# FFN sine argument: integer whole turns from ScalarE, the rest of a turn by VectorE, the phase as the sine's bias

## The chip, the cores and the metric

The kernel runs on one NeuronCore of a Trainium2 chip. It is one program for the five engines: TensorE (PE in the profile, its weight loads PEld), VectorE (DVE), ScalarE (ACT), GpSimd (POOL) and SyncE (SP, which issues most DMAs). Each engine works through its own list of instructions in order; semaphores tie the lists together. The metric is the device time of one execution in microseconds.

## The reference, cut to what matters

The input x has 8 batches of 1024 rows of 256 numbers. The block is adaLN: layer norm, scale and shift from a condition vector; linear attention with 16 heads; a gated residual; layer norm, scale and shift again; a feed-forward network (FFN) of width 1024; a gated residual. The change is in the FFN's transform of the hidden layer:

```
hidden = x @ W1 + b1
imag = w_imag * sin(theta + hidden * 0.1)
quantum_phase = cos(theta) * w_real + sin(theta) * w_imag
q = hidden + quantum_phase * imag * 0.1
act = relu(q)
out = act @ W2 + b2
```

The phases theta are drawn with a spread of some hundreds of radians, so the kernel brings the sine's argument back into half a turn on each side of zero before ScalarE evaluates it.

## The kernel before, in words

The rows are taken in 16 groups of 512 (`GROUPS`; two per batch, `g` = 0 and 1). Every stage is written in transposed form where the FFN needs it: features on the 128 partitions, the 512 rows of a group along the free axis. All FFN and projection products are made of three passes (high x high, high x low, low x high parts of the operands), written by `passes`, lines 1025 to 1027.

The FFN of a group goes in 8 steps `f` (`FC`), each for 128 of the 1024 hidden features. The counter `c` numbers the steps through the whole program, 128 in all. One step runs so:

- PE `ffn_up` (6 matmuls of 512 columns) fills the PSUM bank `U[f % 2]`. It first waits until `add_sine` of step c-2 has read that bank (semaphore `t_s`).
- ACT `turns` (L553) writes y = hidden * 0.1 / 2pi + constant to `wk[f % 4]`, which is the sine's argument in turns.
- DVE `whole_turns` (L865) rounds y to a whole number by adding and subtracting `ROUND`, into `nt[f % 2]`.
- POOL `fraction` (L413) subtracts: `wk = wk - nt`.
- ACT `sine` (L559) takes the sine of `wk` in place.
- DVE `add_sine` (L871) computes `wk = wk * gcoef + U`, and with that the U bank is free.
- POOL `add_bias` (L418) adds b1, ACT `act_high` (L566) writes relu(wk) rounded to `a_hi`, DVE `act_low` (L877) the rest to `a_lo`.
- PE `ffn_down` (12 matmuls of 256 columns) of step c-3 adds to the PSUM banks `Y`.

Everything else is woven between these steps by hand, in the function `window(b, g, do_a, do_b, do_kv)`, which each engine has in its own version: the same `if f == ...` lines in another order. A window is one group's 8 FFN steps. Between them run, for the group four ahead (`H`), its layer norm (DVE `stats_a`, `apply_a`), transposes, the QKV projection (PE `project`) and the key and value sums; for the next group (`J`), the attention's output, its residual, layer norm (DVE `stats_b`, `apply_b` into `xn_b`, with POOL `rstd_b` between) and transposes (PE `transpose_h`, L1126). In the windows of g = 0 the next batch's key-value matrix is also masked (DVE `read_kv`, L803 into `kvm`) and turned (PE `turn_kv`, L1080 and L1082). The last windows leave parts of this out, as no further group is there to prepare; the very last has the FFN steps alone.

On each engine the order is fixed, so an instruction also waits for all that stands before it in its own list. On POOL `fraction(c)` stands ahead of `add_bias(c-1)`; on DVE `add_sine(c-1)`, `whole_turns(c)`, `act_low(c-2)` follow each other; on ACT `turns(c)`, `act_high(c-2)`, `sine(c)`.

Of the kernel before, what the change touches and what calls it, by code (L numbers as in the profile page):

```python
# [13 lines left out]
P = 128  # L14
# [17 lines left out]
TURN_LO = TURN - TURN_HI  # L32
ROUND = 1.5 * 2 ** 23
CONSTS = 7
# [4 lines left out]
def adaln_block(nc, x, Wq, bq, Wk, bk, Wv, bv, Wo, bo, W1, b1, theta, w_re, w_im, W2, b2, c, wmod, out):  # L39
# [24 lines left out]
    with ctx:  # L64
# [19 lines left out]

        CW = 2 * FC + 2 * DC
        cst = sb("cst", [P, BATCH, CW])
        cur_f = sb("cur_f", [P, 2, 2 * FC])
        cur_a = sb("cur_a", [P, 2, DC])
# [63 lines left out]
        g8, neg8, mag8, go8 = wk[0:BATCH, 0, :], wk[0:BATCH, 1, :], wk[0:BATCH, 2, :], wk[0:BATCH, 3, 0:2 * D]  # L152
        qk8 = nt[0:BATCH, 0, :]
        b2f = qp[0:2, 0:2, :].rearrange("p t d -> p (t d)")
        c8, th_rows = nt[0:BATCH, 1, 0:D], nt[0:4 * FC, 1, D:D + P]
# [9 lines left out]
        def sem(name):  # L165
# [31 lines left out]

        curf_s, f1_mm, y_s, kr_s, fr_s, sn_s, t_s, tb_s, ahi_s, alo_s, f2_mm = (
            sem(n) for n in ("curf_s", "f1_mm", "y_s", "kr_s", "fr_s", "sn_s", "t_s", "tb_s", "ahi_s", "alo_s", "f2_mm"))
        z_s, y_out = sem("z_s"), sem("y_out")  # L200
# [144 lines left out]
        def _(gp):  # L345
# [63 lines left out]

            def fraction(c, f):  # L410

                gp.wait_ge(kr_s, c + 1)
                gp.tensor_tensor(wk[:, f % 4, :], wk[:, f % 4, :], nt[:, f % 2, :], ALU.subtract).then_inc(fr_s, 1)  # L413

            def add_bias(c, g, f):
# [27 lines left out]
            def window(b, g, do_a, do_b, do_kv):  # L443
# [5 lines left out]
                for f in range(FC):  # L449
                    c = C + f  # L450
                    if f == 3 and not first:
                        residual(G - 1, *((b, 0) if g else (b - 1, 1)))
                    fraction(c, f)
                    if f == 3 + late and do_b:
                        rstd_b(J)
                    if f == 1 and do_kv:
                        add_exp_k(H - 1)
                    if f > 0:
                        add_bias(c - 1, g, f - 1)
                    elif not first:  # L460
                        add_bias(c - 1, 1 - g, FC - 1)
                    if f == 7 and do_b and do_next(b, g):
                        q_scale(J + 1, b + 1, g)
                    if f == 0 and do_a:
                        rstd_a(H)
                    if f == 5 and do_b and do_next(b, g):
                        q_times_ksum(J + 1, b + 1, g)
                    if f == 4 and do_kv:
                        add_exp_q(H - 1, b + LEAD - 1 if g == 0 else b + LEAD, 1 - g)
# [7 lines left out]
        def _(act):  # L477
# [68 lines left out]
            def turns(c, G, g, f):  # L546

                act.wait_ge(f1_mm, c + 1)
                if f == 0:
                    act.wait_ge(curf_s, G + 1)  # L550
                if not (isinstance(c, int) and c < 4):
                    act.wait_ge(alo_s, c - 3)
                act.activation(wk[:, f % 4, :], U[f % 2][:, :], ACT.Identity, scale=0.1 / TURN,  # L553
                               bias=cur_f[:, g, f:f + 1]).then_inc(y_s, 1)

            def sine(c, f):

                act.wait_ge(fr_s, c + 1)
                act.activation(wk[:, f % 4, :], wk[:, f % 4, :], ACT.Sin, scale=SIN_SCALE).then_inc(sn_s, 1)  # L559

# [40 lines left out]
            def window(b, g, do_a, do_b, do_kv):  # L601
# [4 lines left out]
                for f in range(FC):  # L606
# [27 lines left out]
                    if f == 4 + late and do_b:  # L634
                        h2_high(J, 0, 1 - g)
                        h2_high(J, 1, 1 - g)
                    sine(c, f)
                    if f == 5 and g == 0 and not is_last(b):
# [8 lines left out]
        def _(dve):  # L647
# [45 lines left out]
            def modulation():  # L693
# [5 lines left out]
                for i, j in enumerate((1, 3)):  # L699
                    link(dve.tensor_scalar(cst[:, :, 2 * FC + i * DC:2 * FC + (i + 1) * DC].rearrange("p b k -> p k b"),  # L700
                                           modT[:, j, :, :], 1.0, None, ALU.add))
# [37 lines left out]
            def ffn_bias():  # L739
# [7 lines left out]
                                              in1=th[:, 6, :].unsqueeze(1).broadcast_to([P, BATCH, FC]),  # L747
                                              op0=ALU.mult, op1=ALU.add))


            def scale_a(b, g):

                dve.tensor_copy(cur_a[:, g, :], cst[:, b, 2 * FC:2 * FC + DC]).then_inc(cura_s, 1)

# [77 lines left out]
            def stats_b(J, pair, b, g):  # L832

                if pair == 0:
                    dve.tensor_copy(cur_b[:, g, :], cst[:, b, 2 * FC + DC:CW]).then_inc(curb_s, 1)
                stand_wait(dve, held, x1_s, 2 * J + pair + 1)
# [22 lines left out]

            def whole_turns(c, f):  # L860

                dve.wait_ge(y_s, c + 1)
                if not (isinstance(c, int) and c < 2):
                    dve.wait_ge(fr_s, c - 1)
                dve.tensor_scalar(nt[:, f % 2, :], wk[:, f % 4, :], ROUND, ROUND, ALU.add,  # L865
                                  ALU.subtract).then_inc(kr_s, 1)

# [24 lines left out]
            def take_constants(b, g):  # L892

                dve.tensor_copy(cur_f[:, g, :], cst[:, b, 0:2 * FC]).then_inc(curf_s, 1)

# [63 lines left out]
            def window(b, g, do_a, do_b, do_kv):  # L959
# [7 lines left out]
                for f in range(FC):  # L967
# [12 lines left out]
                    if not (first and f == 0):  # L980
                        add_sine(c - 1, (f - 1) % FC)
                    whole_turns(c, f)
                    if not (first and f < 2):
# [345 lines left out]
```

## Time and profile before

| | |
|---|---|
| median of 3 runs | 858.53 us (858.46 to 861.45) |
| the profiled execution, first to last instruction | 858.4 us |
| granted TensorE clock, mean | 0.964 of full |
| PE busy | 762.5 us (89%) |
| weight loads (PEld) busy | 619.7 us (72%) |
| DVE busy | 640.7 us (75%) |
| POOL busy | 557.5 us (65%) |
| ACT busy | 422.1 us (49%) |
| DMA | 29 GB/s over the span |

The profiled execution carries no time apart from its span. Busy time is an average over stages: about 104 us of set-up and the first groups' projections, 12 full windows to about 696 us, and four thinner ones. Idle time of an engine is put down to the instruction that released it, so a row such as "PE ... <- DVE xn_b" says how long PE stood still and for what. PE's ends are modelled: matmuls overlap, and their starts tell more than their lengths.

### The profile page before, as it was taken

To read this page: it belongs to the slowest core of one execution; us is meant where nothing else is said; L and a number is where in the kernel's file an instruction comes from. 1 tells how busy PE (TensorE), PEld (TensorE's weight loads), DVE (VectorE), ACT (ScalarE), POOL (GpSimd) and SP (SyncE) were. 2 spreads that over 40 slices of the span, in tenths; PEclk is the share of its full clock that TensorE was granted. 3 is DMA by queue.
4 is the path that set the end of the run, shared out by engine and by line. 5 is a ranking of instruction groups with operands and counts; after the bars stand their busy time and mean duration, and the time that the engine had idled before them with its cause. 6 is when DMAs were issued, how large, how long until landed. Compare 5 with 4: busy or idle time off the path is not lost. (4 is left out here: it accounts for less than half of the span.)

```text
span 858.4 us, 13453 instructions
## 1 busy us (share of the span) xinstructions
PE 762.5 (89%) x4267; PEld 619.7 (72%) x4267; DVE 640.7 (75%) x1231; ACT 422.1 (49%) x682; POOL 557.5 (65%) x579
## 2 busy tenths in 40 slices
PE   6999698999798998989889997989989888888884
PEld 4767476877677876877768776877868777776764
DVE  4846775887969787697969788697868958676653
ACT  1434363656346464645536464454646553444442
POOL 2134365686667786576757776577856866778574
PEclk9989998999999998999999998999999999999999
DMA  4340000000200001000200002000000000000000
GB/s 174 120 150 13 0 1 1 13 26 1 81 7 32 1 15 64 12 25 0 80 0 12 25 0 80 12 25 0 31 0 12 24 1 32 2 24 7 25 26 24
DMA packets 9908, 25.26 MB, mean 29 GB/s; under 512 B 1026, under 2 KB 6222, under 8 KB 8852
## 3 DMA queue, kind: packets, MB, share of 16 engines
q1 hardware_dynamic: 9740, 24.81, 8.0%
q8 instruction: 17, 0.28, 0.1%
q14 instruction: 15, 0.12, 0.0%
q10 hardware_dynamic: 136, 0.05, 0.0%
HBM read 16.38 MB, written 8.48 MB: 29 GB/s over the span
## 5 line engine op out<-in xcount | busy, mean ns | idle before, releaser
L413 POOL TENSOR_TENSOR wk<-wk,nt 128x512 f32<-128x512 f32 x128 | 199.1, 1556 | 167.7 <-DVE nt L865 167.7
L559 ACT ACTIVATE wk<-wk 128x512 f32<-128x512 f32 x128 | 80.8, 631 | 161.7 <-POOL wk L413 161.6
L1025 PE MATMUL Y<-w_hi,a_hi 128*128 128x256 f32 x512 | 150.0, 293 | 6.7 <-DVE a_lo L877 6.7
L877 DVE SCALAR_TENSOR_TENSOR a_lo<-wk,a_hi 128x512 fp32r<-128x512 f32 x128 | 134.2, 1048 | 23.8 <-ACT a_hi L566 21.8
L871 DVE SCALAR_TENSOR_TENSOR wk<-wk,gcoef,U 128x512 f32<-128x512 f32 x128 | 94.2, 736 | 67.1 <-ACT wk L559 66.8
L1026 PE MATMUL Y<-w_lo,a_hi 128*128 128x256 f32 x512 | 143.1, 279 | 0.0
L1027 PE MATMUL Y<-w_hi,a_lo 128*128 128x256 f32 x512 | 142.8, 279 | 0.0
L1025 PE MATMUL U<-h_hi,w_hi 128*128 128x512 f32 x256 | 112.7, 440 | 12.2 <-DVE wk L871 10.1
L553 ACT ACTIVATE wk<-U,cur_f 128x512 f32<-128x512 f32 x128 | 86.9, 679 | 60.9 <-PE U L1027 60.9
L1025 PEld LDWEIGHTS Y<-w_hi,a_hi 128*128 128x128 f32 x512 | 96.9, 189 | 18.0 <-DVE a_lo L877 8.8
L865 DVE TENSOR_SCALAR nt<-wk 128x512 f32<-128x512 f32 x128 | 67.2, 525 | 51.7 <-ACT wk L553 51.6
L1027 PE MATMUL U<-h_hi,w_lo 128*128 128x512 f32 x256 | 103.8, 405 | 0.0
L1026 PE MATMUL U<-h_lo,w_hi 128*128 128x512 f32 x256 | 103.5, 404 | 0.0
L1026 PEld LDWEIGHTS Y<-w_lo,a_hi 128*128 128x128 f32 x512 | 96.8, 189 | 3.1
L1027 PEld LDWEIGHTS Y<-w_hi,a_lo 128*128 128x128 f32 x512 | 97.1, 190 | 0.0
L418 POOL TENSOR_SCALAR wk<-wk,cur_f 128x512 f32<-128x512 f32 x128 | 95.7, 747 | 0.9 <-DVE wk L871 0.9
L566 ACT ACTIVATE a_hi<-wk 128x512 fp32r<-128x512 f32 x128 | 79.7, 622 | 19.9 <-POOL wk L418 19.8
L507 ACT ACTIVATE er<-Q 128x512 f32<-128x512 f32 x64 | 38.1, 599 | 101.8 <-PE Q L1055 79.1
L388 POOL TENSOR_TENSOR kf<-kf,er 128x512 f32<-128x512 f32 x32 | 48.0, 1514 | 47.9 <-ACT er L513 47.4
L1025 PEld LDWEIGHTS U<-h_hi,w_hi 128*128 128x128 f32 x256 | 50.0, 195 | 21.9 <-DVE wk L871 10.4
L235 POOL TENSOR_TENSOR qp<-q_ring,kvT_ks 128x256 f32<-128x256 f32 x60 | 49.2, 851 | 17.2 <-ACT kvT_ks L532 11.1
L1027 PEld LDWEIGHTS U<-h_hi,w_lo 128*128 128x128 f32 x256 | 49.9, 195 | 11.8
(184 smaller groups left out, 1631.4 us busy)
## 6 DMA issues: line engine op xcount, KB each, us to landing
xr<-in_L_attn_x SPq DMA_DIRECT2D x8, 1024.0 KB, 5.2
out<-xr SPq DMA_DIRECT2D x16, 512.0 KB, 2.6
stage<-in_L_ffn_W SPq DMA_DIRECT2D x2, 1024.0 KB, 5.3
q_ring<-in_L_wmod SPq DMA_DIRECT2D x1, 1536.0 KB, 6.2
ga_b<-full_rows SPq DMA_DIRECT2D x8, 128.0 KB, 2.7
bv_b<-full_rows SPq DMA_DIRECT2D x8, 128.0 KB, 3.0
gb_b<-full_rows SPq DMA_DIRECT2D x8, 128.0 KB, 2.9
stage<-in_L_attn_Wq SPq DMA_DIRECT2D x1, 256.0 KB, 9.2
```

The costliest lines, as they stand in the source:

```text
L235: eng.tensor_tensor(qp[:, t, :], q_ring[:, b % 2, g * TPG + t, :], kvT_ks[:, D:2 * D], ALU.mult).then_inc(q_mul, 1)
L413: gp.tensor_tensor(wk[:, f % 4, :], wk[:, f % 4, :], nt[:, f % 2, :], ALU.subtract).then_inc(fr_s, 1)
L418: gp.tensor_scalar(wk[:, f % 4, :], wk[:, f % 4, :], 1.0, cur_f[:, g, FC + f:FC + f + 1], ALU.mult, ALU.add).then_inc(tb_s, 1)
L553: act.activation(wk[:, f % 4, :], U[f % 2][:, :], ACT.Identity, scale=0.1 / TURN, bias=cur_f[:, g, f:f + 1]).then_inc(y_s, 1)
L559: act.activation(wk[:, f % 4, :], wk[:, f % 4, :], ACT.Sin, scale=SIN_SCALE).then_inc(sn_s, 1)
L566: act.activation(a_hi[:, f % 2, :], wk[:, f % 4, :], ACT.Relu).then_inc(ahi_s, 1)
L865: dve.tensor_scalar(nt[:, f % 2, :], wk[:, f % 4, :], ROUND, ROUND, ALU.add, ALU.subtract).then_inc(kr_s, 1)
L871: dve.scalar_tensor_tensor(out=wk[:, f % 4, :], in0=wk[:, f % 4, :], scalar=gcoef[:, f:f + 1], in1=U[f % 2][:, :], op0=ALU.mult, op1=ALU.a ...
L877: dve.scalar_tensor_tensor(out=a_lo[:, f % 2, :], in0=wk[:, f % 4, :], scalar=0.0, in1=a_hi[:, f % 2, :].bitcast(F32), op0=ALU.max, op1=AL ...
L1025: pe.matmul(out, a[0], b[0], start=first, stop=False)
L1026: pe.matmul(out, a[0], b[1], start=False, stop=False)
L1027: return pe.matmul(out, a[1], b[0], start=False, stop=last)
```

## The change

ACT now writes the argument in turns straight to an integer tile (`turns_i`, the tile `nt` seen as int32), which makes whole turns of it. DVE then computes, from the PSUM bank itself, `wk = U * 0.1 / 2pi - turns_i`, in one instruction (`part_turn`). The constant part of the argument is not in this difference; it comes back as the bias of the sine on ACT, for which the constants' tile gets a third block (`cst`, `cur_f`: 24 columns in place of 16, with one more small DVE instruction in the set-up). POOL's `fraction` goes, and with it the semaphore `y_s`. ACT's wait ahead of the first instruction was for `act_low` of step c-4 (`alo_s`, as the tile `wk` was overwritten); now it is for `part_turn` of step c-2 (`fr_s`, as `nt` has two buffers).

```diff
-ROUND = 1.5 * 2 ** 23
...
+        turns_i = nt[:, :, :].bitcast(I32)
...
-            def fraction(c, f):
-
-                gp.wait_ge(kr_s, c + 1)
-                gp.tensor_tensor(wk[:, f % 4, :], wk[:, f % 4, :], nt[:, f % 2, :], ALU.subtract).then_inc(fr_s, 1)
...
-                    fraction(c, f)
...
-                if not (isinstance(c, int) and c < 4):
-                    act.wait_ge(alo_s, c - 3)
-                act.activation(wk[:, f % 4, :], U[f % 2][:, :], ACT.Identity, scale=0.1 / TURN,
-                               bias=cur_f[:, g, f:f + 1]).then_inc(y_s, 1)
-
-            def sine(c, f):
+                if not (isinstance(c, int) and c < 2):
+                    act.wait_ge(fr_s, c - 1)
+                act.activation(turns_i[:, f % 2, :], U[f % 2][:, :], ACT.Identity, scale=0.1 / TURN,
+                               bias=cur_f[:, g, f:f + 1]).then_inc(kr_s, 1)
+
+            def sine(c, g, f):
 
                 act.wait_ge(fr_s, c + 1)
-                act.activation(wk[:, f % 4, :], wk[:, f % 4, :], ACT.Sin, scale=SIN_SCALE).then_inc(sn_s, 1)
+                act.activation(wk[:, f % 4, :], wk[:, f % 4, :], ACT.Sin, scale=SIN_SCALE,
+                               bias=cur_f[:, g, 2 * FC + f:2 * FC + f + 1]).then_inc(sn_s, 1)
...
+                link(dve.tensor_scalar(cst[:, :, 2 * FC:3 * FC], cst[:, :, 0:FC], SIN_SCALE, None, ALU.mult))
...
-            def whole_turns(c, f):
-
-                dve.wait_ge(y_s, c + 1)
-                if not (isinstance(c, int) and c < 2):
-                    dve.wait_ge(fr_s, c - 1)
-                dve.tensor_scalar(nt[:, f % 2, :], wk[:, f % 4, :], ROUND, ROUND, ALU.add,
-                                  ALU.subtract).then_inc(kr_s, 1)
+            def part_turn(c, f):
+
+                dve.wait_ge(kr_s, c + 1)
+                dve.scalar_tensor_tensor(out=wk[:, f % 4, :], in0=U[f % 2][:, :], scalar=0.1 / TURN,
+                                         in1=turns_i[:, f % 2, :], op0=ALU.mult, op1=ALU.subtract).then_inc(fr_s, 1)
...
-                    whole_turns(c, f)
+                    part_turn(c, f)
```

On POOL this is what stands in a row from step f = 4 to the end of a window with g = 0 before (L413 is `fraction`, L418 `add_bias`, L396, L235 and L241 work of the attention):

```order
69 L413 TENSOR_TENSOR wk<-wk,nt 128x512
70 L418 TENSOR_SCALAR wk<-wk,cur_f 128x512
71 L396 TENSOR_TENSOR q_ring<-q_ring,er 128x512 x2
72 L413 TENSOR_TENSOR wk<-wk,nt 128x512
73 L418 TENSOR_SCALAR wk<-wk,cur_f 128x512
74 L235 TENSOR_TENSOR qp<-q_ring,kvT_ks 128x256 x4
```

and the same piece of the changed kernel, where L413 is the line number of `add_bias` (ISA rows are waits against a register):

```order
89 L413 TENSOR_SCALAR wk<-wk,cur_f 128x512
90 L396 ISA
91 L396 TENSOR_TENSOR q_ring<-q_ring,er 128x512
92 L396 ISA
93 L396 TENSOR_TENSOR q_ring<-q_ring,er 128x512
94 L223 ISA
95 L413 TENSOR_SCALAR wk<-wk,cur_f 128x512
```

The two-input subtraction is gone from every step, and `add_bias` follows on the other work at once. On DVE, at step f = 2 of a window, this stood in a row before (`add_sine`, `whole_turns`, `act_low`, then the gate and the residual):

```order
185 L871 SCALAR_TENSOR_TENSOR wk<-wk,gcoef,U 128x512
186 L865 TENSOR_SCALAR nt<-wk 128x512
187 L877 SCALAR_TENSOR_TENSOR a_lo<-wk,a_hi 128x512
188 L888 TENSOR_TENSOR zv<-Y,gb_b 128x512 x2
189 L829 TENSOR_TENSOR xr<-V,xr 128x512
```

and stands now:

```order
186 L865 SCALAR_TENSOR_TENSOR wk<-wk,gcoef,U 128x512
187 L859 SCALAR_TENSOR_TENSOR wk<-U,nt 128x512
188 L871 SCALAR_TENSOR_TENSOR a_lo<-wk,a_hi 128x512
189 L882 TENSOR_TENSOR zv<-Y,gb_b 128x512 x2
190 L825 TENSOR_TENSOR xr<-V,xr 128x512
```

The places are the same; the one-input instruction on SBUF has become a two-input one with an operand in PSUM.

## Rows read from the trace of the kernel before

**Rows 1.** The page, part 1: busy time and share of each engine.

```profile
PE 762.5 (89%) x4267; PEld 619.7 (72%) x4267; DVE 640.7 (75%) x1231; ACT 422.1 (49%) x682; POOL 557.5 (65%) x579
```

**Rows 2.** Stretches, one window each: PE, PEld, DVE, ACT, POOL busy, clock, DMA.

```profile
299.90:354.10 54.20, 48.48 (x268) 39.49 (x267) 40.83 (x80) 26.52 (x43) 35.45 (x37) 0.94 0.09 32
399.90:452.30 52.40, 46.68 (x268) 38.09 (x267) 41.49 (x80) 26.64 (x43) 35.52 (x37) 0.97 0.08 33
452.30:498.10 45.80, 43.60 (x258) 36.13 (x257) 38.13 (x70) 26.16 (x42) 34.45 (x36) 1.00 0.05 17
...
814.40:858.40 44.00, 28.49 (x177) 23.95 (x175) 19.80 (x31) 15.71 (x27) 27.16 (x27) 0.97 0.06 24
```

**Rows 3.** Waits of the program: who waited, for whom: us, times, longest.

```profile
ACT wk L559 <- POOL wk L413: 161.6, 100, 3.8
...
PE Q L1126 <- DVE xn_b L849: 26.3, 15, 2.8
...
PE KV L1080 <- DVE kvm L803: 13.4, 7, 2.2
...
PE U L1025 <- DVE wk L871: 10.1, 11, 1.6
...
PE Y L1025 <- DVE a_lo L877: 6.7, 6, 2.5
PE Y L1153 <- DVE zv L888: 6.7, 12, 0.7
...
PE Q L1102 <- POOL qp L241: 4.4, 5, 0.9
```

**Rows 4.** Timeline of PE in a full window: start, length, instruction.

```profile
400.94 0.28 PE L1025 MATMUL Y<-w_hi,a_hi 128*128 128x256 f32 x1
401.06 0.28 PE L1026 MATMUL Y<-w_lo,a_hi 128*128 128x256 f32 x1
```

**Rows 5.** The page, part 5: count, busy us, mean ns, idle before.

```profile
L413 POOL TENSOR_TENSOR wk<-wk,nt 128x512 f32<-128x512 f32 x128 | 199.1, 1556 | 167.7 <-DVE nt L865 167.7
L559 ACT ACTIVATE wk<-wk 128x512 f32<-128x512 f32 x128 | 80.8, 631 | 161.7 <-POOL wk L413 161.6
...
L877 DVE SCALAR_TENSOR_TENSOR a_lo<-wk,a_hi 128x512 fp32r<-128x512 f32 x128 | 134.2, 1048 | 23.8 <-ACT a_hi L566 21.8
L871 DVE SCALAR_TENSOR_TENSOR wk<-wk,gcoef,U 128x512 f32<-128x512 f32 x128 | 94.2, 736 | 67.1 <-ACT wk L559 66.8
...
L553 ACT ACTIVATE wk<-U,cur_f 128x512 f32<-128x512 f32 x128 | 86.9, 679 | 60.9 <-PE U L1027 60.9
L865 DVE TENSOR_SCALAR nt<-wk 128x512 f32<-128x512 f32 x128 | 67.2, 525 | 51.7 <-ACT wk L553 51.6
```

**Rows 6.** Timeline of DVE and POOL where they meet in full windows.

```profile
428.62 2.54 POOL L396 TENSOR_TENSOR q_ring<-q_ring,er 128x512 f32 x2
428.76 2.54 DVE L803 TENSOR_TENSOR kvm<-kvx,mask 128x128 f32<-128x128 f32 x2
431.36 0.44 PE L1080 MATMUL KV<-ident,kvm 128*128 128x128 f32 x2 [2.16 <-DVE kvm L803]
...
447.81 1.30 POOL L413 TENSOR_TENSOR wk<-wk,nt 128x512 f32<-128x512 f32 x1 [4.23 <-DVE nt L865]
447.82 1.83 DVE L877 SCALAR_TENSOR_TENSOR a_lo<-wk,a_hi 128x512 fp32r<-128x512 f32 x1
```

**Rows 7.** Timeline of the last window, DVE, POOL and ACT: one FFN step.

```profile
839.47 0.42 DVE L865 TENSOR_SCALAR nt<-wk 128x512 f32<-128x512 f32 x1
...
843.10 0.42 DVE L865 TENSOR_SCALAR nt<-wk 128x512 f32<-128x512 f32 x1
...
843.60 1.76 POOL L413 TENSOR_TENSOR wk<-wk,nt 128x512 f32<-128x512 f32 x1 [1.19 <-DVE nt L865]
845.39 0.63 ACT L559 ACTIVATE wk<-wk 128x512 f32<-128x512 f32 x1 [1.90 <-POOL wk L413]
846.06 0.75 DVE L871 SCALAR_TENSOR_TENSOR wk<-wk,gcoef,U 128x512 f32<-128x512 f32 x1 [1.84 <-ACT wk L559]
```

More of the change, by code:

```diff
@@ L83, in adaln_block @@
         b2_rows = sb("b2_rows", [2, 2 * D], F32R)
-        CW = 2 * FC + 2 * DC
+        CW = 3 * FC + 2 * DC
         cst = sb("cst", [P, BATCH, CW])
-        cur_f = sb("cur_f", [P, 2, 2 * FC])
+        cur_f = sb("cur_f", [P, 2, 3 * FC])
         cur_a = sb("cur_a", [P, 2, DC])
@@ L196, in adaln_block @@
         tr_h, h2_hi_s, h2_lo_s = sem("tr_h"), sem("h2_hi_s"), sem("h2_lo_s")
-        curf_s, f1_mm, y_s, kr_s, fr_s, sn_s, t_s, tb_s, ahi_s, alo_s, f2_mm = (
-            sem(n) for n in ("curf_s", "f1_mm", "y_s", "kr_s", "fr_s", "sn_s", "t_s", "tb_s", "ahi_s", "alo_s", "f2_mm"))
+        curf_s, f1_mm, kr_s, fr_s, sn_s, t_s, tb_s, ahi_s, alo_s, f2_mm = (
+            sem(n) for n in ("curf_s", "f1_mm", "kr_s", "fr_s", "sn_s", "t_s", "tb_s", "ahi_s", "alo_s", "f2_mm"))
         z_s, y_out = sem("z_s"), sem("y_out")
@@ L636, in window @@
                         h2_high(J, 1, 1 - g)
-                    sine(c, f)
+                    sine(c, g, f)
                     if f == 5 and g == 0 and not is_last(b):
@@ L699, in modulation @@
                 for i, j in enumerate((1, 3)):
-                    link(dve.tensor_scalar(cst[:, :, 2 * FC + i * DC:2 * FC + (i + 1) * DC].rearrange("p b k -> p k b"),
+                    link(dve.tensor_scalar(cst[:, :, 3 * FC + i * DC:3 * FC + (i + 1) * DC].rearrange("p b k -> p k b"),
                                            modT[:, j, :, :], 1.0, None, ALU.add))
@@ L748, in ffn_bias @@
                                               op0=ALU.mult, op1=ALU.add))
+                link(dve.tensor_scalar(cst[:, :, 2 * FC:3 * FC], cst[:, :, 0:FC], SIN_SCALE, None, ALU.mult))
             def scale_a(b, g):
-                dve.tensor_copy(cur_a[:, g, :], cst[:, b, 2 * FC:2 * FC + DC]).then_inc(cura_s, 1)
+                dve.tensor_copy(cur_a[:, g, :], cst[:, b, 3 * FC:3 * FC + DC]).then_inc(cura_s, 1)
             def stats_a(H, b, g):
@@ L834, in stats_b @@
                 if pair == 0:
-                    dve.tensor_copy(cur_b[:, g, :], cst[:, b, 2 * FC + DC:CW]).then_inc(curb_s, 1)
+                    dve.tensor_copy(cur_b[:, g, :], cst[:, b, 3 * FC + DC:CW]).then_inc(curb_s, 1)
                 stand_wait(dve, held, x1_s, 2 * J + pair + 1)
@@ L892, in take_constants @@
             def take_constants(b, g):
-                dve.tensor_copy(cur_f[:, g, :], cst[:, b, 0:2 * FC]).then_inc(curf_s, 1)
+                dve.tensor_copy(cur_f[:, g, :], cst[:, b, 0:3 * FC]).then_inc(curf_s, 1)
             early_constants()
```

## The prediction

> **What bounds the kernel now.** I read the busy shares first [rows 1]: PE 89%, DVE 75%, POOL 65%, ACT 49%. An average hides which engine ends what, so next come the stretches, one per window [rows 2]. A full window with g = 1 takes 45.8 us and PE is busy for 43.6 of it; one with g = 0 takes 52.4 or 54.2 us, PE busy 46.7 or 48.5; the last window, FFN steps alone, takes 44.0 us with PE busy for only 28.5. So two regimes: in the twelve full windows PE is nearly packed, in the last four it is not.
>
> The largest waits of the program belong to the chain that is changed: ACT stands 161.6 us for POOL's subtraction, in 100 waits [rows 3]. That is idle time of an engine with half its time free, and not what the change is worth. The same list by PE's rows [rows 3] is: for `xn_b` 26.3 us (15 waits), for `kvm` 13.4 (7), for `add_sine` (the U bank) 10.1 (11), for `act_low` 6.7 (6), for the gated output `zv` 6.7 (12), for POOL's scaled q 4.4 (5). Together 67.6 us in 56 waits. Almost all the change can give back in the windows is in these rows and in the clock below.
>
> Is PE really packed where it is busy? A matmul of 256 columns is shown 0.28 us long, but the next starts 0.12 us later [rows 4], so busy time overstates by up to 0.28 - 0.12 = 0.16 us ahead of every wait: 56 x 0.16 = 9 us of more standing still. Between waits the pitch is steady. The Trainium skill (Perfetto Trace Analysis, Identifying the Most-Contended Engine) says that matmul busy time is a bad measure of the room left and that the busy share of weight loads is the good one. By it, at the 72% of the whole program, a quarter of the time would be open; I weigh that as a rival below.
>
> **The clock.** The full windows with g = 1 run at 1.00; those with g = 0 at 0.97 or 0.94 [rows 2], that is some microseconds at the lower of the two levels (1.2 GHz), worth 52.4 x 0.03 = 1.6 us or 54.2 x 0.06 = 3.3 us. What sets g = 0 apart is the wait for `kvm`, 2.16 us long in the row that I show [rows 6]. Six such windows: 10 to 20 us in all.
>
> **The change part by part.**
>
> POOL loses `fraction`: 128 x 1.556 = 199.1 us of work [rows 5]. POOL is not the bound by itself, so this counts through three things: the FFN chain, the work that stands behind `fraction` on POOL, and the SBUF traffic that DVE meets.
>
> DVE gives up 128 x 0.525 = 67.2 us and takes on a two-input instruction that reads PSUM and SBUF and writes SBUF. Its twin in shape is `add_sine`, 0.736 us [rows 5]; an integer operand is in no row of that size. Lower bound 0.525 (the old one's mean: nothing lost), upper bound 1.048, the mean of `act_low` [rows 5], which is also two-input but with both in SBUF. I take 0.74, by the twin: +27 us of DVE work, 1.7 us a window. The Trainium skill (VectorE: DVE Perf Modes, Why PSUM operands drop a tier) speaks against the change here: a PSUM operand rules out the double rate that fp32 has from SBUF. The rows agree, 0.42 alone [rows 7] against 0.736.
>
> What hides these 27 us is DVE's idle quarter, and what pays for part of it is contention. At 447.8 us `fraction` and `act_low` start together: POOL takes 1.30 and DVE 1.83 us; in the last window POOL takes 1.76 instead [rows 6, 7]. Alone `act_low` takes about 0.7 (like `add_sine` beside it), so of its 1.048 about 0.35 x 128 = 45 us are waiting for POOL, for all POOL partners together. Between 0 and 45 go with `fraction`; I take 20. DVE's total then stays about where it was (+7), and POOL's other work starts up to 1.6 us earlier per step.
>
> ACT: `turns` writes int32 instead of fp32, same size, 0.679 us [rows 5]; the sine gets a bias as `turns` has one. Bounds 0 and +0.2 us each, taken as 0; at 49% busy either is hidden. Its new wait, for `part_turn` of step c-2, has been met long before, since `sine(c-2)` has already waited for it on the same engine. If it were not, `act_high`, exps and sines queue behind it. The one more set-up instruction and the 24 columns: nothing, beside DMAs and projections, 0.2 us without them.
>
> The chain of a step, in the last window [rows 7]: `whole_turns` at 839.47 and again at 843.10, a period of 3.63 us, made of 0.42, POOL 1.76, sine 0.63, `add_sine` 0.75 and hand-overs. The new loop is 0.74 + 0.63 + 0.75 + two hand-overs of 0.05 = 2.2 us. Late next is PE: 6 matmuls of 0.23 (twice the 256-column pitch) and 12 of 0.115 [rows 4] make 2.8 us. So 0.8 us a step there, 7 steps, and the final chain is shorter by 3.63 - 2.2 = 1.4 us and the spared hand-overs: 44.0 us should become about 36.
>
> Now the sum over PE's waits [rows 3]:
> - for `add_sine`: all gone, 10.1.
> - for `act_low`: these lie in the last two windows; 5.2 of 6.7, as the very last chunk still has its latency.
> - for POOL's q: DVE's normaliser stands behind an `act_low` that met `fraction` (1.83, [rows 6]) and comes 0.9 earlier: 4.0 of 4.4.
> - for `zv`: 3 of 6.7. It stands in a dense stretch of DVE, behind `part_turn` (+0.3) but also behind layer norm work that POOL disturbs less.
> - for `kvm`: POOL's L396 and DVE's `kvm` run side by side, 2.54 us each for two [rows 6]. L396 stood behind `fraction` and `add_bias`; it now starts about 1.7 us earlier and meets DVE sooner. About half: 7 of 13.4.
> - for `xn_b`: DVE itself is full ahead of it, `part_turn` adds 0.3 twice and the contention relief gives it back. Only the last windows gain: 6 of 26.3.
> Sum 35.3. About 35 of the waits go, with 0.16 hidden each: 5.6. The clock: the wait that goes ahead of the drops is halved, so I take 8 of the 10 to 20 and what the last windows have. Together 48.9 us. From the execution's own 858.4 us that gives 809.5, and the median of the runs is 0.1 above it: **810 us**.
>
> **The bounds.** If the three soft terms (`kvm`, `xn_b`, `zv`) and the clock give nothing, 24 of the 49 go and the time is 834. If the contention relief is the full 45 us and `part_turn` costs nothing extra, half as much again comes: 73, giving 785.
>
> **The rivals.**
>
> *PE stays full and DVE's dense stretches eat the rest.* `part_turn` is slower than the one it replaces and stands ahead of `zv`, `xn_b` and `kvm`. Then only the waits for `add_sine` and `act_low` go, 15.3 us, with 15 x 0.16 = 2.4 hidden and 2 at the end: 858.4 - 19.7 = 839. For it: PE at 43.6 of 45.8 us. Against: the wait for `kvm` is plainly POOL's and DVE's meeting.
>
> *DVE becomes the bound, and the kernel gets slower.* The place is steps 1 to 5 of a full window, where DVE carries the layer norms; the price is `part_turn` at `act_low`'s 1.048 us if its SBUF operand meets POOL in the same way: 0.52 x 5 steps x 12 windows = 31 us on the path, against some 17 won in the thin windows: 872 us. It decides from a mean of about 0.9 us. Against it: `add_sine` has one SBUF input too and its mean, 736 ns, is near its time alone, 0.75 [rows 5, 7].
>
> *Contention only changes partners.* POOL's L396, L388 and L235 come earlier and fall upon `act_low` and the layer norms in full windows, costing as much as the thin windows give: 858, no change. Against it: POOL has 199 us less to meet DVE with.
>
> *PE is not packed at all,* what the skill's rule of weight loads gives. As a mechanism of this kernel: all 67.6 + 9 us of waits and 15 us of clock go, 767 us. Against it: DVE at 41.5 of 52.4 us [rows 2] keeps its order and its dense stretches, and the pitch of 0.12 us shows no room inside PE's blocks.
>
> **How the numbers follow.** The forecast 0.70, with its own range 796 to 826; PE full 0.15; DVE the bound 0.04; partners changed 0.05; all waits gone 0.06. A measurement of this kernel can tell about 0.5%, 4.3 us, from no change. Faster: 0.70 + 0.15 + 0.06 = 0.91; same 0.05; slower 0.04. The range that holds 8 in 10 takes in the forecast and most of the first rival, down towards the bound below: 792 to 840.
>
> **What would show it.** DVE's new group (U, nt to wk) at 0.72 to 0.78 us mean; POOL's busy time near 360 us; `act_low`'s mean down from 1048 to about 900 ns; ACT's wait before the sine released by DVE and far shorter; no PE wait for `add_sine`; last window 36 us; full windows with g = 1 at about 45.3 us, with g = 0 at 48 to 50; the wait for `xn_b` still there in every full window. It would be wrong if the new instruction's mean were 0.9 or more, if DVE passed 95% in the full windows, or if the full windows kept their length.

## The result, and the profile after

| | median | runs | ratio to the kernel before | 95% interval |
|---|---|---|---|---|
| before | 859.77 us | 858.46 to 861.45 | | |
| changed | 817.03 us | 810.28 to 821.05 | 0.9504 | 0.9452 to 0.9556 |
| changed, once more beside later experiments | 811.37 us | 808.26 to 815.85 | 0.9436 | 0.9398 to 0.9473 |

Faster by 5 to 6%. 810 was forecast, with a range of 792 to 840. The profiled execution has a span of 819.2 us (821.05 us as a run).

The page, part 1, to be set beside [rows 1], and the four costliest groups that answer to [rows 5]:

```profile
PE 756.0 (92%) x4267; PEld 619.4 (76%) x4267; DVE 607.4 (74%) x1232; ACT 432.2 (53%) x682; POOL 350.5 (43%) x451
...
L859 DVE SCALAR_TENSOR_TENSOR wk<-U,nt 128x512 f32<-128x512 f32 x128 | 87.8, 686 | 86.8 <-ACT nt L547 86.7
...
L871 DVE SCALAR_TENSOR_TENSOR a_lo<-wk,a_hi 128x512 fp32r<-128x512 f32 x128 | 108.1, 844 | 28.0 <-ACT a_hi L561 28.0
...
L553 ACT ACTIVATE wk<-wk,cur_f 128x512 f32<-128x512 f32 x128 | 92.4, 722 | 30.3 <-DVE wk L859 30.1
L865 DVE SCALAR_TENSOR_TENSOR wk<-wk,gcoef,U 128x512 f32<-128x512 f32 x128 | 93.9, 733 | 16.7 <-ACT wk L553 16.5
```

POOL is down by 207 us. DVE has taken on a longer instruction (686 ns in place of 525) and is still busy for 33 us less. The sine on ACT became longer, 722 in place of 631 ns.

PE's waits, which answer to [rows 3]:

```profile
PE Q L1120 <- DVE xn_b L845: 20.0, 14, 2.3
PE KV L1074 <- DVE kvm L799: 6.2, 6, 1.1
PE Y L1147 <- DVE zv L882: 6.0, 12, 0.6
...
PE Y L1019 <- DVE a_lo L871: 2.4, 3, 1.5
```

The wait for POOL's q is gone from the list, and 0.3 us is left of the 10.1 for `add_sine`. Stretches of one window each, which answer to [rows 2] (columns as there):

```profile
389.50:438.40 48.90, 45.52 (x267) 37.67 (x266) 38.72 (x77) 27.02 (x43) 22.85 (x30) 1.00 0.10 35
438.40:484.00 45.60, 43.81 (x259) 36.32 (x258) 35.38 (x72) 26.60 (x42) 21.35 (x28) 1.00 0.05 17
197.50:249.50 52.00, 48.62 (x267) 39.78 (x266) 38.54 (x78) 27.02 (x43) 22.38 (x30) 0.93 0.09 34
783.10:819.20 36.10, 27.37 (x178) 24.11 (x176) 20.59 (x31) 16.62 (x26) 12.64 (x17) 0.94 0.07 30
```

A window with g = 0 takes 48.9 us at full clock, or 52.0 us where the clock fell in it (mean granted clock 0.93); with g = 1 it keeps its length, 45.6; the last one went from 44.0 to 36.1.

For the experiments I cut each profile at the first `turns` of every group (each execution has 16) and sum the windows by kind. Set-up stands apart: it took 102 to 110 us in the profiles of this study, without any edit that touches it. So where a profile has a long or short set-up, the sums of windows are the better measure.

| kernel, profiled execution | set-up | six g = 0 | six g = 1 | last four |
|---|---|---|---|---|
| before, 858.4 us | 105.1 | 317.4 | 274.2 | 161.6 |
| changed, 819.2 us | 105.0 | 298.4 | 272.7 | 143.1 |
| changed again, 812.2 us | 105.3 | 292.3 | 272.4 | 142.1 |

So about half of the gain lies in the g = 0 windows, half in the last four, and almost none in the six with g = 1.

### The profile page after: what moved, and what is told of

Same layout as the page of the kernel before. It is cut to its first block, busy times and chain, and to the rows that moved or that the text cites. A ratio compares the mean times of both kernels' runs of the same rounds, so it can differ in the third digit from the quotient of the medians.

```text
span 819.2 us, 13122 instructions
## 1 busy us (share of the span) xinstructions
PE 756.0 (92%) x4267; PEld 619.4 (76%) x4267; DVE 607.4 (74%) x1232; ACT 432.2 (53%) x682; POOL 350.5 (43%) x451
## 4 chain that ended last, share of the span: by engine, by line
PE 54%; DVE 25%; issue 9%; ACT 5%; POOL 3%; DMA 1%; DVEq 1%; POOLq 0%; SPq 0%; ACTq 0%
PE U L1019 5%; PE U L1020 5%; PE U L1021 5%; DVE xn_a L766 4%; PE Y L1019 4%; PE Y L1020 4%; PE Y L1021 4%; PE Q L1019 4%; PE Q L1021 3%; PE Q L1020 3%; PE V L1019 3%; PE Q L1049 3%; DVE xn_b L845 3%; DVE a_lo L871 2%; DVE st_b L834 2%
## 5 line engine op out<-in xcount | busy, mean ns | idle before, releaser
L859 DVE SCALAR_TENSOR_TENSOR wk<-U,nt 128x512 f32<-128x512 f32 x128 | 87.8, 686 | 86.8 <-ACT nt L547 86.7
L413 POOL TENSOR_SCALAR wk<-wk,cur_f 128x512 f32<-128x512 f32 x128 | 89.9, 703 | 136.6 <-DVE wk L865 136.5
L547 ACT ACTIVATE nt<-U,cur_f 128x512 int32<-128x512 f32 x128 | 87.9, 687 | 108.5 <-PE U L1021 106.9
L1021 PE MATMUL Y<-w_hi,a_lo 128*128 128x256 f32 x512 | 144.8, 283 | 0.0
L871 DVE SCALAR_TENSOR_TENSOR a_lo<-wk,a_hi 128x512 fp32r<-128x512 f32 x128 | 108.1, 844 | 28.0 <-ACT a_hi L561 28.0
L1019 PE MATMUL U<-h_hi,w_hi 128*128 128x512 f32 x256 | 111.0, 434 | 2.3 <-DVE h_lo L851 1.9
L553 ACT ACTIVATE wk<-wk,cur_f 128x512 f32<-128x512 f32 x128 | 92.4, 722 | 30.3 <-DVE wk L859 30.1
L388 POOL TENSOR_TENSOR kf<-kf,er 128x512 f32<-128x512 f32 x32 | 44.6, 1398 | 73.5 <-ACT er L507 73.1
L241 POOL TENSOR_TENSOR qp<-q_ring,rno 128x256 f32<-128x256 f32 x60 | 36.6, 641 | 88.4 <-DVE rno L819 88.4
L421 POOL TENSOR_TENSOR xr<-zv,xr 128x256 f32 (+1 forms) x64 | 45.8, 743 | 34.7 <-DVE zv L882 34.7
L235 POOL TENSOR_TENSOR qp<-q_ring,kvT_ks 128x256 f32<-128x256 f32 x60 | 47.9, 829 | 25.1 <-ACT kvT_ks L526 17.1
```

What stands on the lines that cost most here:

```text
L235: eng.tensor_tensor(qp[:, t, :], q_ring[:, b % 2, g * TPG + t, :], kvT_ks[:, D:2 * D], ALU.mult).then_inc(q_mul, 1)
L413: gp.tensor_scalar(wk[:, f % 4, :], wk[:, f % 4, :], 1.0, cur_f[:, g, FC + f:FC + f + 1], ALU.mult, ALU.add).then_inc(tb_s, 1)
L421: gp.tensor_tensor(place, zv[:, t, :], place, ALU.add).then_inc(y_out, 1)
L547: act.activation(turns_i[:, f % 2, :], U[f % 2][:, :], ACT.Identity, scale=0.1 / TURN, bias=cur_f[:, g, f:f + 1]).then_inc(kr_s, 1)
L859: dve.scalar_tensor_tensor(out=wk[:, f % 4, :], in0=U[f % 2][:, :], scalar=0.1 / TURN, in1=turns_i[:, f % 2, :], op0=ALU.mult, op1=ALU.sub ...
L871: dve.scalar_tensor_tensor(out=a_lo[:, f % 2, :], in0=wk[:, f % 4, :], scalar=0.0, in1=a_hi[:, f % 2, :].bitcast(F32), op0=ALU.max, op1=AL ...
```

## The experiments

Two theories stood at the start. A: the gain is the chain of a step, in which the sine no longer waits for POOL. B: it is what POOL's 199 us did to others, by its queue (the work that stands behind the subtraction on POOL) or by its SBUF traffic (DVE instructions that take longer while POOL reads and writes SBUF). Unless something else is said, an edit is made to the changed kernel; `...` marks lines left out.

**A load on GpSimd that nobody waits for.**

```diff
+                gp.wait_ge(fr_s, c + 1)
...
+                gp.tensor_tensor(dz[:, :], w1_hi[:, 0, 0:N].bitcast(F32), w1_lo[:, 1, 0:N].bitcast(F32),
+                                 ALU.subtract).then_inc(dm_s, 1)
```

> The changed kernel (817 us), and on GpSimd at the place of the removed subtraction a subtraction of the same size (128x512, two inputs in SBUF) of constant tiles into a scratch tile, released by part_turn of the same step. Nobody but GpSimd's own queue waits for it. Theory A (the time came out of the step's chain: sine no longer waits for GpSimd): the load costs little, 817 to 826 us, since the sine is free of it. Theory B (it came from freeing GpSimd's queue and the SBUF interface that it shares with VectorE: act_low, kvm, the normaliser): most of it comes back, 835 to 850 us. Theory C (clock alone): no change, 817 within 4 us, with the same number of clock drops.

Measured 849.32 us, ratio 0.9879 (0.9836 to 0.9923), inside what theory B expected. The load's mean is 1547 ns, like the old subtraction's 1556. Theory A fails as the whole cause: three quarters of the gain is gone, though the sine waits for no part of POOL. Windows: g = 0 314.5, g = 1 275.5, last four 154.0 us.

**The same load, put into the chain.** The kernel with the load, and the sine waits for the load:

```diff
-                act.wait_ge(fr_s, c + 1)
+                act.wait_ge(dm_s, c + 1)
                 act.activation(wk[:, f % 4, :], wk[:, f % 4, :], ACT.Sin, scale=SIN_SCALE,
```

> As the run with the GpSimd load, and in addition the sine waits for that load, so that GpSimd stands in the chain of a step again. Theory A: all of the gain goes, and part_turn's 0.16 us over whole_turns is left as a loss: 858 to 866 us; the last window takes 44 us again. Theory B: little more than the load by itself, within 5 us of it. The difference of the two runs is the price of the chain, the difference of the first and the changed kernel the price of queue and interface.

Measured 858.71 us, ratio 0.9977 (0.9939 to 1.0015): the kernel before, for all that can be measured. The chain alone is the difference to the run above, some 9 us of 859; this kernel's own times lie between 850 and 863 us, and by the intervals of the two ratios the 9 is uncertain by about 5. That is more than the 5 us that theory B allowed for it. The profiled execution was a fast one (851.5 us); its windows say where the chain counts: the last four take 163.9 us in place of 154.0, the g = 1 windows 275.7 in place of 275.5, and the g = 0 windows 309.7 in place of 314.5, with a clock drop less. ACT waited for POOL even longer than in the kernel before (161.6 us), and that is worth these few microseconds:

```profile
ACT wk L565 <- POOL dz L416: 177.5, 108, 3.8
...
PE Q L1132 <- DVE xn_b L857: 23.0, 15, 2.5
```

**A load of the same length with hardly any SBUF traffic.** This parts the queue from the SBUF traffic. The edit is shown against the kernel with the full load.

```diff
-                gp.tensor_tensor(dz[:, :], w1_hi[:, 0, 0:N].bitcast(F32), w1_lo[:, 1, 0:N].bitcast(F32),
-                                 ALU.subtract).then_inc(dm_s, 1)
+                gp.tensor_tensor(dz[:, 0:6], ones[:, 0:6], mask[:, 0:6], ALU.pow).then_inc(dm_s, 1)
```

> The changed kernel with a load on GpSimd at the place of the removed subtraction that takes queue time and hardly any SBUF traffic: a power of 128x6 elements (one of 128x4 takes 1.02 us, so about 1.3 us expected). The load of the same length with full SBUF traffic gave 849 us. If the queue alone does it (work behind the load on GpSimd starts later), about 845 us. If the shared SBUF interface does it, near 820 us. The wait for kvm says which: about 14 us in the first case, 6 in the second.

Measured 810.03 us, ratio 0.9465 (0.9426 to 0.9504), no slower than the changed kernel. It landed ten microseconds below what either case expected. The lengths of the two loads, from part 5 of each page:

```profile
L416 POOL TENSOR_TENSOR dz<-w_hi,w_lo 128x512 f32<-128x512 f32 x128 | 198.0, 1547 | 184.5 <-DVE wk L871 184.4
```

```profile
L416 POOL TENSOR_TENSOR dz<-ones,mask 128x6 f32<-128x6 f32 x128 | 202.0, 1578 | 163.5 <-DVE wk L870 163.3
```

200 us of POOL's queue cost nothing, and the same 200 us with 512 elements a partition cost 39 us (by the medians; 35 by the ratios, as the two were measured at different times, and 41 by the windows of the two profiles). So it is the SBUF traffic and not the queue. One place can be seen at step 4 of a g = 0 window, where DVE masks the key-value matrix (L803, L807, L811 here) while POOL works. DVE and POOL with the full load:

```profile
420.55 1.05 DVE L807 TENSOR_SCALAR ksr<-ones,KV 128x128 f32<-128x128 f32 x1
...
422.30 2.53 DVE L811 TENSOR_TENSOR kvm<-kvx,mask 128x128 f32<-128x128 f32 x2
```

```profile
419.84 1.67 POOL L416 TENSOR_TENSOR dz<-w_hi,w_lo 128x512 f32<-128x512 f32 x1 [2.45 <-DVE wk L871]
...
422.15 2.53 POOL L397 TENSOR_TENSOR q_ring<-q_ring,er 128x512 f32 x2
```

and with the queue-only load, DVE and POOL at the same place:

```profile
406.18 0.28 DVE L806 TENSOR_SCALAR ksr<-ones,KV 128x128 f32<-128x128 f32 x1
...
406.95 0.49 DVE L810 TENSOR_TENSOR kvm<-kvx,mask 128x128 f32<-128x128 f32 x2
```

```profile
405.48 1.70 POOL L416 TENSOR_TENSOR dz<-ones,mask 128x6 f32<-128x6 f32 x1 [2.45 <-DVE wk L870]
...
407.98 2.52 POOL L397 TENSOR_TENSOR q_ring<-q_ring,er 128x512 f32 x2
```

With the full load the DVE instruction ends with the POOL instruction that it meets: `ksr`, 0.28 us long by itself, ends at 421.6 with the load (421.5), and the pair of `kvm` at 424.8 with L397 (424.7). With the queue-only load, `ksr` runs beside the load and is not slowed at all, and `kvm` is over at 407.4, before L397 begins at 407.98. In the changed kernel L396 begins earlier and `ksr` meets it; POOL's row, then DVE's:

```profile
414.60 2.98 POOL L396 TENSOR_TENSOR q_ring<-q_ring,er 128x512 f32 x2
```

```profile
415.36 1.06 DVE L795 TENSOR_SCALAR ksr<-ones,KV 128x128 f32<-128x128 f32 x1
...
416.61 1.06 DVE L795 TENSOR_SCALAR ksr<-ones,KV 128x128 f32<-128x128 f32 x1
417.70 0.49 DVE L799 TENSOR_TENSOR kvm<-kvx,mask 128x128 f32<-128x128 f32 x2
```

That is the 1.1 us wait for `kvm` that is left, where 2.2 us stood before [rows 6]. Over the whole program `kvm` fell from 1055 to 288 ns and `ksr` rose from 651 to 866 ns. The queue-only load even helps in the g = 0 windows (282.1 us for the six): it puts L396 off until DVE is through. It costs in the last four, 148.1 us.

**The reordering that keeps TensorE from standing at kvm.**

```diff
-                    if f == 4 and g == 0 and not is_last(b):
-                        read_kv(b + 1)
                     if f == 4 + late and do_b:
                         h2_low(J, 0, 1 - g)
                         h2_low(J, 1, 1 - g)
+                    if f == 4 and g == 0 and not is_last(b):
+                        read_kv(b + 1)
...
-                    if f == 5 and g == 0 and not is_last(b):
-                        turn_kv(b + 1)
...
                         project(H, 0, bh)
+                    if f == 5 and g == 0 and not is_last(b):
+                        turn_kv(b + 1)
```

> The changed kernel with two steps of the g = 0 windows reordered: VectorE writes h2_low ahead of reading the key-value matrix, and TensorE turns that matrix behind the first projection in place of ahead of it. The waits for kvm (6.2 us in 6) and for h_lo behind it (0.65 us each) should go: about 10 us less, 807 us, if order is what makes TensorE stand there. If the clock drops (three of 6.8 us in the six full g = 0 windows of the changed kernel's profile, each costing 3 us) come from that stall, they go too: 800 us, clock 0.98 or more. Rival: the wait moves on to the kvT copy, GpSimd's q_times_ksum and the m products, 817 us unchanged.

Measured 800.12 us (797.67 to 803.29), ratio 0.9297 (0.9263 to 0.9330): the fastest kernel of this study, as expected for the case that the clock drops go with the wait. The g = 0 windows take 46.9 us each after the first (six: 278.2), at full clock:

```profile
295.00:341.90 46.90, 45.12 (x267) 37.61 (x267) 37.82 (x77) 27.16 (x43) 22.08 (x28) 1.00 0.13 42
341.90:387.40 45.50, 43.75 (x257) 36.34 (x257) 35.06 (x70) 26.61 (x44) 22.02 (x28) 1.00 0.03 12
```

**The reordering with the load, and the reordering on the kernel before.** The edits are those already shown, combined.

> The reordered kernel (800 us) with the full GpSimd load. If in the full windows the load costs its time through the wait for kvm and the clock drops behind it, the reordering takes that away: only the four thin windows pay, 11 us as measured, and a few for zv: 812 to 818 us. If the load costs by itself wherever it stands, 800 + 32 = 832 us.

Measured 819.34 us, ratio 0.9566 (0.9525 to 0.9607). The load costs 32 to 38 us without the reordering and 19 with it (23 by the ratios). In the g = 0 windows it now costs 3.8 us for six (282.0 against 278.2), where it cost 16 to 22; the last four pay 10.2, the g = 1 windows 3.1.

> The kernel before with the reordering alone. If the full windows of the kernel before lose their time at kvm and in the clock behind it, they come down as the changed kernel's do: g = 0 windows from 52 to 54 us to about 47.5, the thin windows keep their length: 858 - 6 x 5.5 = 825 us. Then the change by itself would be worth some 25 us on the reordered kernel in place of 42. If the reordering needs GpSimd's free time, 850 us or more.

Measured 829.22 us, ratio 0.9650 (0.9589 to 0.9712). Six g = 0 windows take 285.9 us in place of 317.4, the last four 162.9 as before. The change is thus worth 29 us on top of the reordering (829 to 800), of which 20 lie in the last four windows, and 42 to 49 us without it: about a third of its gain is the stall at `kvm`, which another order of two blocks removes as well.

**VectorE's room, from two sides.** The kernel before with the subtraction on VectorE:

```diff
-                    fraction(c, f)
...
+                dve.wait_ge(kr_s, c + 1)
+                dve.tensor_tensor(wk[:, f % 4, :], wk[:, f % 4, :], nt[:, f % 2, :], ALU.subtract).then_inc(fr_s, 1)
```

> The kernel before, with the subtraction moved from GpSimd to VectorE and all else left (whole_turns as it was, then a two-input subtraction from SBUF, about 0.68 us). VectorE then does about 0.42 + 0.68 + 0.05 = 1.15 us a step where the changed kernel does 0.69, 59 us more in all. Theory A (taking GpSimd out of the chain is what counts and VectorE has room): 820 to 832 us. Rival (VectorE's dense stretches set the full windows, so each added 0.46 us in steps 1 to 5 shows): 12 windows x 5 x 0.46 = 28 us on top of the changed kernel, 845 us.

Measured 856.23 us, ratio 0.9949 (0.9918 to 0.9980): both numbers that were expected were too low. Means were 522 and 915 ns, so a step costs DVE 0.75 us more than in the changed kernel, not 0.46. The subtraction has both inputs in SBUF: it takes 0.69 us at the least and up to 1.12, and none of those that ran with POOL idle took longer than 0.69. The g = 1 windows grow to 48.4 us and PE now waits for `act_low` and `zv`:

```profile
PE Y L1021 <- DVE a_lo L873: 18.0, 20, 1.4
PE Y L1149 <- DVE zv L884: 15.8, 12, 1.3
```

And the changed kernel with `part_turn` done twice:

```diff
                 dve.wait_ge(kr_s, c + 1)
+                dve.scalar_tensor_tensor(out=dz[:, :], in0=U[f % 2][:, :], scalar=0.1 / TURN,
+                                         in1=turns_i[:, f % 2, :], op0=ALU.mult, op1=ALU.subtract)
```

> The changed kernel with part_turn done twice on VectorE, the first into a scratch tile: 128 x 0.69 = 88 us more VectorE work, 0.69 us more in each step's chain. It says what room VectorE has. If TensorE bounds the full windows and VectorE's idle 26% hides it: 825 us. If VectorE's dense stretches set the waits for xn_b and zv (my bound from above in the prediction): steps 1 to 5 of 12 windows at 0.69 us are 41 us, 858 us. The run that subtracts on VectorE (1.44 us a step in place of 0.69, 856 us) speaks for the second.

Measured 843.75 us, ratio 0.9833 (0.9780 to 0.9886), between the two. 88 us more on DVE cost 0.0329 of 858, 28 us (27 and 32 by the medians of the changed kernel's two sets of runs): g = 1 windows 285.3 us (+13), last four 147.8 (+5), g = 0 301.3 (+3 and +9), and this profile's set-up was 5 us longer. VectorE is idle for a quarter of the time, and about a third of what is added to it is paid.

**The sine without its phase.** The phase is left out of the computation and the sine's scale is 0.4 of its value.

```diff
-                act.activation(wk[:, f % 4, :], wk[:, f % 4, :], ACT.Sin, scale=SIN_SCALE,
-                               bias=cur_f[:, g, 2 * FC + f:2 * FC + f + 1]).then_inc(sn_s, 1)
+                act.activation(wk[:, f % 4, :], wk[:, f % 4, :], ACT.Sin, scale=0.4 * SIN_SCALE).then_inc(sn_s, 1)
```

> The changed kernel with a sine that has no bias (the phase is left out of the computation, and the scale is 0.4 of its value, so that the argument stays in range). The sine's mean was 631 ns before and 722 ns with the bias. If the bias per partition costs the 90 ns, the mean is back at 631. The time: ScalarE has half its time free, so no change in the full windows; about 0 to 2 us less in the thin ones.

Measured 814.23 us, ratio 0.9478 (0.9439 to 0.9516), beside 0.9436 of the changed kernel, run at the same time: no gain. The sine takes 630 ns again, so the bias costs 92 ns or 11.8 us of ACT, and all of it is hidden. (The other scale is not what does it: before, at the full scale and without bias, the mean was 631.)

```profile
L553 ACT ACTIVATE wk<-wk 128x512 f32<-128x512 f32 x128 | 80.6, 630 | 31.7 <-DVE wk L858 31.6
```

**The changed kernel again.**

> The changed kernel once more, beside the others of this call, with more rounds: 817 us within 5. Its four executions so far spread from 810 to 821 us with the clock from 0.991 to 0.972. If the spread is the clock's, this profile's windows of equal clock match those of the first profile (48.9 us for g = 0) and only the number of 52 us windows differs.

Measured 811.37 us (808.26 to 815.85), just outside the 817 within 5 that was expected. Its windows of equal clock have the same length (48.9, 45.5 us). No g = 0 window but the first lost clock here; in the first profile two did, for 3.1 us each.

**An edit that moved nothing.**

```diff
-                    if f == 4 and do_kv:
-                        add_exp_q(H - 1, b + LEAD - 1 if g == 0 else b + LEAD, 1 - g)
...
+                    if f == 5 and do_kv:
+                        add_exp_q(H - 1, b + LEAD - 1 if g == 0 else b + LEAD, 1 - g)
                     if f > 0:
                         add_bias(c - 1, g, f - 1)
```

> The changed kernel with one GpSimd step moved: add_exp_q (two subtractions' worth of SBUF traffic, 2.5 us) one FFN step later, from step 4 to step 5, so that it does not run beside VectorE's kvm and ksr. With the queue-only load, which put it off by as much, the g = 0 windows took 47.2 us in place of 48.9 and had no clock drops. Theory (the interface shared with VectorE, at this one place, sets the g = 0 windows): 47.2 us again, waits for kvm gone, 817 - 6 x 1.7 - 6 for the clock = 801 to 807 us. Rival (the wait moves to the q product or another VectorE instruction): 815 or more.

Measured 812.52 us, ratio 0.9450 (0.9406 to 0.9494). 801 to 807 was expected. This is a miss of the edit, and tests neither case: on GpSimd the step was the last of step 4 and became the first of step 5, and nothing stands between, so the five engines' lists of instructions are the same as in the changed kernel. PE waited for `kvm` 6.5 us in 6, as in the changed kernel. Read it as a third set of runs of the changed kernel. Moving L396 by itself was not tried.

**A second reordering, against the wait for xn_b.** It is made to the reordered kernel.

```diff
-                    if f == 4 + late and do_b:
-                        apply_b(J, bj, gj)
...
                         add_sine(c - 1, (f - 1) % FC)
+                    if f == 4 + late and do_b:
+                        apply_b(J, bj, gj)
...
                     ffn_up(c, G, g, f)
+                    if f == 5 + late and do_b:
+                        if do_a:
+                            pe.wait_ge(hT_lo_s, 2 * H + 2)
+                        transpose_h(J)
```

> The reordered kernel (800 us) with a second reordering against the wait for xn_b (20 us, 1.4 to 2.3 us in each window but the last): VectorE does add_sine of the last step ahead of apply_b, and TensorE does ffn_up of step 5 ahead of the transposes of xn_b. If the wait is only a matter of order, up to 1.4 us of each window goes: 785 us. If VectorE's dense stretch just hands it on to the projection behind it (it needs h2_lo, 1.4 us after the transposes), 1 us or less of each window: 792 to 800 us.

Measured 820.98 us, ratio 0.9563 (0.9517 to 0.9610): 21 us slower than the reordered kernel, which neither case foresaw. The rows of DVE and POOL at the place give a part of the reason:

```profile
412.22 3.67 DVE L845 TENSOR_SCALAR xn_b<-xr,mv_b,rs_b 128x256 f32 x4
```

```profile
411.80 1.39 POOL L413 TENSOR_SCALAR wk<-wk,cur_f 128x512 f32<-128x512 f32 x2
413.16 2.58 POOL L396 TENSOR_TENSOR q_ring<-q_ring,er 128x512 f32 x2
```

`apply_b` took 1.77 us for its four; 0.7 us later in DVE's list it meets L396 and ends with it, 1.9 us longer. It is the SBUF traffic once more. PE's waits for `xn_b` grew from 20.3 to 27.8 us, and all of PE's idle time by 12 us; what made up the rest of the 21 us was not traced, and the new place of `ffn_up` was not tried by itself.

## Why the prediction was right, step by step

**Time and place.** 810 us was forecast, and 817 and 811 were measured. (The forecast was added up as a span; a run's time lies 1.8 us above its span, as 821.05 and 819.2 show, so it should have said 811.) The last window was to be 36 us (36.1), a full one with g = 1 45.3 (45.6), one with g = 0 48 to 50 (48.9, or 52.0 with a clock drop). The `xn_b` wait was to stay in every full window, and did. Of the other signs, ACT's wait before the sine is DVE's and short (30 us), POOL is busy for 350.5 us (near 360), `act_low` takes 844 ns (about 900), and `part_turn` at 686 ns is a little below its 0.72 to 0.78.

**PE's waits.** Forecast off / measured off, by [rows 3] and the list after: `add_sine` 10.1 / 9.8; `act_low` 5.2 / 4.3; POOL's q 4.0 / 4.4; `zv` 3 / 0.7; `kvm` 7 / 7.2; `xn_b` 6 / 6.3. Sum 35.3 / 32.7. The one whose size failed is `zv`; why so little of it went was not traced. One came out by luck: the 6 us for `xn_b` were to come from the last windows only, as the full ones had nothing to give. The waits of the last four windows, before and after:

```profile
PE Q L1126 <- DVE xn_b L849: 7.5, 3, 2.8
```

```profile
PE Q L1120 <- DVE xn_b L845: 6.3, 3, 2.3
```

Only 1.2 us went there. The other 5 went in the full windows, where each wait fell from 1.6 or 1.7 to 1.3 us: it seems that there the relief was more than `part_turn` took, where I had set the two equal.

**The sum.** 48.9 us were forecast, and the two profiles of the changed kernel are 39.2 and 46.2 us shorter than the one before. Of the 39.2, PE's idle time makes 32.7 and its busy time 6.5 (762.5 to 756.0), and the clock alone accounts for that. So the 5.6 us that were said to hide in PE's busy time, 0.16 ahead of each wait, did not show: that term and `zv` were sized too high. That 817 and 811 still lie so near 810 owes something to the clock, which gave back more in the second profile than I took.

**The step's loop.** 2.8 us a step, set by PE, was right. In the last window of the changed kernel `part_turn` begins 2.82 us apart, in DVE's timeline:

```profile
799.78 0.69 DVE L859 SCALAR_TENSOR_TENSOR wk<-U,nt 128x512 f32<-128x512 f32 x1 [0.58 <-ACT nt L547]
...
802.60 0.69 DVE L859 SCALAR_TENSOR_TENSOR wk<-U,nt 128x512 f32<-128x512 f32 x1 [0.58 <-ACT nt L547]
```

**VectorE.** `part_turn` was put at 0.74 and took 0.686 us. The prediction set `whole_turns` at 0.42 us beside `add_sine` at 0.736 and found the Trainium skill's rule that a PSUM operand rules out the double rate (VectorE: DVE Perf Modes, Why PSUM operands drop a tier) borne out. Those rows do not show it, for the two differ in their number of inputs too. A two-input instruction with both in SBUF takes as long: 0.69 us for the subtraction on VectorE and 0.68 for `act_low` where nothing slowed them, against 0.69 for `part_turn`. So the 0.69 is the price of a second input wherever it lies, and no run here shows a cost of PSUM.

The contention term was mis-sized. I took 20 us of relief and bounded it by 45, from `act_low` alone. DVE fell by 33.3 us although the new instruction added 20.6, so the relief was 54 us. `act_low` gave 26 of it, `kvm` 12, the small copy ahead of the layer norm (1252 to 160 ns) 11 and the layer norm behind it (`xn_a`) 8; `ksr` and another small copy (`cur_b`, 152 to 552 ns) took 7 back. All but `act_low` lay outside my bound. `whole_turns` had met POOL too (0.42 us by itself, 0.525 on the mean), which made the new instruction's surplus small. How much of the 54 us was on the path of the windows was not measured; PE's waits fell by 33 us from all causes.

**POOL.** Three things were named without their shares: the chain, the queue and the SBUF traffic. The runs give them. Chain: some 9 us, in the last four windows. Queue: nothing net; it costs 5 to 6 us in the last four and gives more back (10 to 16) in the g = 0 windows by chance of timing. SBUF traffic: the 35 to 41 us between two loads of equal length. The prediction put the `kvm` term down to L396 starting some 1.7 us earlier and meeting DVE sooner, and took half without working it out. The mechanism was right: against DVE's `kvx`, ahead of `ksr`, L396 began 2.4 us earlier (1.9 us behind it before, 0.5 ahead of it now), left `kvm` and met the two `ksr`. That it left just half was luck.

**The clock.** I took 8 us. The granted clock's missing share of the twelve full windows comes to about 18 us before, and 10 and 3 in the two profiles of the changed kernel: 8 and 15 us came back. The kernel before lost clock in all of its six full g = 0 windows; the changed one in three of six in its first profile and in one in its second (and in one each with the edit that moved nothing and without the phase). In the kernels that leave DVE's work as it is, the drops go with how long PE stands for `kvm`: 2.1 to 2.4 us before and with the full load off the path (a drop in six of six windows; five of six with the load in the chain), 1.1 us in the changed kernel (a drop in some), none with the reordering or the queue-only load (none behind the first window). The drops come behind the stall: in the kernel before PE stands until 431.36 [rows 6], and the window around it ran at 0.97. It is not the whole rule. With more work on DVE the wait for `kvm` is 0.6 us or less, and yet the clock fell in four of six g = 0 and four of six g = 1 windows where VectorE subtracts, and in one of each with the doubled `part_turn`; there PE has other waits, for `xn_b` of up to 2.2 and 1.9 us and, where VectorE subtracts, for `act_low` and `zv` of up to 1.4 and 1.3. The first window differs too, with drops in some profiles of each kind. What decides stayed open.

**The rivals.** *PE stays full* had `zv` right (it gave nearly nothing), but `kvm` gave what was forecast. *DVE becomes the bound* has its slope from the doubled `part_turn`: 28 us for 0.69 us a step, so at 0.52 us a step some 21 us would have been lost where I wrote 31 (an estimate); the mechanism is real, and the shorter instruction kept away from it. *Contention only changes partners* happened in small: `ksr` for `kvm` at half the price, and one small copy for another. *PE is not packed*: the g = 1 windows did not move (45.8 to 45.6 us) with POOL 40% less busy, and the whole program's gain is less than the 67.6 us of waits that this rival needs. What room the share of weight loads leaves, this change did not reach; that there is none was not shown.

## What to carry to other kernels

Idle time of the engine that waits longest (162 us of ACT before, 178 with the load in the chain) was worth some 9 us; look for the waits of the packed engine and sum those. Work on GpSimd that nobody waits for is not free: while it moves SBUF data, a VectorE instruction on SBUF tensors can be held until it ends, and a 0.28 us instruction becomes 1.05. When a stall is due to order, move the consumer before speeding up the producer: two blocks in another place gave 11 to 17 us on the changed kernel, and 26 to 31 us on the kernel before, where the packed engine stood twice as long.

## What the runs showed of the hardware

- A two-input VectorE instruction with one input in PSUM is untouched by GpSimd's work: all 128 of `part_turn` took 674 to 693 ns, though most ran while GpSimd was busy, and all of `add_sine` 649 to 752. With both in SBUF it is not: `act_low` takes 678 to 1371 ns in the changed kernel, and the subtraction in the kernel that does it on VectorE 691 to 1116, with a mean of 915.
- One input does not save it: `ksr` (0.28 to 1.08 us), the layer norm's `xn_b` and small copies, all from SBUF, are slowed too. The layer norm's statistics (`st_a`, `st_b`), also from SBUF, are not: 0.40 to 0.43 us throughout.
- GpSimd's power of 128x6 elements takes 1.31 us at the least and 1.58 on the mean, as long as its two-input subtraction of 128x512 (1.26 and 1.55).
- ScalarE wrote the integer tile at the price of the fp32 one, 687 against 679 ns. A per-partition bias on a sine of 128x512 costs 92 ns (722 against 630).
- Executions of one kernel on one chip differ by 13 us (808 to 821). The clock is one reason, as it falls in some windows or does not: 48.9 or 52.0 us for the same instructions. The set-up is another, 102 to 110 us in the profiles shown here.
